# Homes of buffers by 2048 bytes, and six rows of down weights expanded beside the last output products

**Trace summary.** The page is one execution under the profiler, slowest core; times in us unless marked ns, Lnnn a source line. Parts: engine busy times, 40 slices in busy tenths (PEclk is TensorE's granted clock), DMA queues, the critical chain, the costliest instruction groups (busy, mean ns, idle before and its releaser), DMA issues.

```text
span 1051.3 us, 16707 instructions
## 1 busy us (share of the span) xinstructions
PE 1027.3 (98%) x5668; PEld 803.4 (76%) x5668; DVE 833.6 (79%) x1550; ACT 519.8 (49%) x895; POOL 229.2 (22%) x193
## 2 busy tenths in 40 slices
PE   6999999999999999999999999999999999999995
PEld 3777787778787877557788888888888888888884
DVE  6575887887788769679978878878888789788787
ACT  4556354425442545465555365374464564653532
POOL 0000202200220012334521321312312313213122
PEclk9999999999999999999999999999999999999998
DMA  9712312322222224344301030030210210200202
GB/s 346 278 58 91 131 61 92 120 74 89 93 79 90 73 72 150 111 170 166 121 1 41 1 131 2 23 110 1 91 40 1 90 40 1 91 1 4 88 1 80
DMA packets 29796, 86.76 MB, mean 83 GB/s; under 512 B 5268, under 2 KB 6804, under 8 KB 24344
## 3 DMA queue, kind: packets, MB, share of 16 engines
q1 hardware_dynamic: 27416, 72.61, 20.4%
q0 software_dynamic: 1008, 7.34, 1.7%
q10 hardware_dynamic: 1296, 5.86, 1.4%
HBM read 63.17 MB, written 22.63 MB: 82 GB/s over the span
## 4 chain that ended last, share of the span: by engine, by line
PE 92%; DVE 4%; issue 2%; DMA 1%; ACT 1%; SPq 0%; DVEq 0%; ACTq 0%
PE bank L116 81%; PE bank L1296 3%; PE bank L1967 1%; PE bank L1144 1%; PE bank L1134 1%; PE bank L1123 1%; PE bank L1336 1%; DMA down_scale<-in_down_scales 1%; DVE acc L1902 1%; PE bank L1224 1%; PE bank L1111 1%; DMA wmod_sb<-in_wmod 1%; DVE h_lo L757 0%; DVE h_hi L756 0%; PE bank L1274 0%
## 5 line engine op out<-in xcount | busy, mean ns | idle before, releaser
L1902 DVE SCALAR_TENSOR_TENSOR acc<-bank,scale,acc 128x512 f32<-128x512 f32 x528 | 368.4, 744 | 93.1 <-PE bank L116 93.1
L116 PE MATMUL bank<-h_hi,gu_w 128*128 128x512 f32 x704 | 281.6, 400 | 1.3 <-DVE acc L1902 1.2
L116 PE MATMUL bank<-h_lo,gu_w 128*128 128x512 f32 x704 | 276.9, 393 | 0.0
L116 PE MATMUL bank<-down_w,hid_hi 128*128 128x512 f32 x704 | 217.6, 390 | 0.2
L1669 POOL TENSOR_TENSOR hid_lo<-gate,hid_hi 128x512 fp32r<-128x512 f32 x87 | 112.7, 1295 | 389.5 <-ACT hid_hi L1739 389.5
L1768 ACT ACTIVATE acc<-bank,scale 128x512 f32<-128x512 f32 x176 | 119.2, 683 | 117.8 <-PE bank L116 117.7
L116 PEld LDWEIGHTS bank<-h_hi,gu_w 128*128 128x128 f32 x704 | 132.0, 187 | 35.7 <-DVE acc L1902 5.3
L116 PEld LDWEIGHTS bank<-down_w,hid_hi 128*128 128x128 f32 x704 | 131.6, 188 | 31.6 <-issue 2.2
L116 PEld LDWEIGHTS bank<-h_lo,gu_w 128*128 128x128 f32 x704 | 132.2, 188 | 30.7 <-issue 0.2
L116 PE MATMUL bank<-down_w,hid_lo 128*128 128x512 f32 x352 | 139.1, 395 | 0.0
L1739 ACT ACTIVATE hid_hi<-gate 128x512 fp32r<-128x512 f32 x87 | 55.1, 633 | 154.0 <-DVE gate L1885 151.5
(11 more groups left out here) (195 smaller groups left out, 1599.4 us busy)
## 6 DMA issues: line engine op xcount, KB each, us to landing
x_in<-x_after_attention SPq DMA_DIRECT2D x8, 1028.0 KB, 4.9
x_in<-in_x SPq DMA_DIRECT2D x8, 1024.0 KB, 5.0
x_res<-x_after_attention SPq DMA_DIRECT2D x7, 1028.0 KB, 6.2
x<-in_x SPq DMA_DIRECT2D x7, 1024.0 KB, 5.4
out<-o_sb POOLq DMA_DIRECT2D x7, 1024.0 KB, 8.8
words<-in_gu_down_words SPq DMA_DIRECT2D x22, 256.0 KB, 2.7
gate_up_values<-words SPq DMA_DIRECT2D x22, 256.0 KB, 2.0
gu_w<-gate_up_values SPq DMA_DIRECT2D x11, 512.0 KB, 8.0
```

The lines of the kernel that those rows point to most:

```text
L116: last = nc.tensor.matmul(out, stationary, moving, start=start_first and i == 0, stop=stop_last and i == len(parts) - 1)
L1902: nc.vector.scalar_tensor_tensor(acc[s][u][:], part[(2 * g + u) % 4][:], scale[:, u, f, g:g + 1], acc[s][u][:], ALU.mult, ALU.add).then_in ...
```

**Timings so far.**

- time, median of 3: 1052.91 us (1052.22 to 1053.72)
- the profiled execution: 1052.97 us, span 1051.3 us
- PE busy: 1027.3 us (98%), 5668 matmuls
- PEld busy: 803.4 us (76%)
- DVE busy: 833.6 us (79%)
- ACT busy: 519.8 us (49%)
- POOL busy: 229.2 us (22%)
- chain that ended last: PE 92%, DVE 4%, issue 2%, DMA 1%, ACT 1%
- gate_up matmuls, h_hi and h_lo by gu_w: 704 of 400 ns, 704 of 393 ns
- down matmuls, down_w by hid_hi and hid_lo: 704 of 390 ns, 352 of 395 ns

**Reference program.**

```python
x = L0_attn_x
mod = (_silu(L0_c) @ L0_wmod).reshape(L0_c.shape[0], 6, 1, -1)
sa, ca, ga, sb, cb, gb = (mod[:, 0], ..., mod[:, 5])
ga, gb = ...                      # sign kept, magnitude at least 0.25
h = _layernorm(x) * (1 + ca) + sa
x = x + ga * _L0_attn_ref(h, wq, bq, wk, bk, wv, bv, wo, bo)
h = _layernorm(x) * (1 + cb) + sb
x = x + gb * _L0_ffn_ref(h, gate_up_packed, gate_up_scales, down_packed, down_scales)

# attention: Q, K = elu(.) + 1; out = Q (K^T V) / (Q sum(K)) for each head, then @ wo.T + bo
# MLP:
w_gu = _dequant_fp4(gate_up_packed, gate_up_scales, 128)      # 2816 x 512
w_down = _dequant_fp4(down_packed, down_scales, 128)          # 512 x 1408
h = silu(gate) * up
y = einsum(h, w_down); y = y / sqrt(mean(y * y) + 1e-6)
```

**Change tried.** Declarations are moved so that buffers lie elsewhere: a gap of 32 bytes between the two input buffers is dropped, v_sb (three times 2112 bytes) goes behind h_hi and h_lo, and in the MLP 32 bytes go in ahead of gu_w and out of the gap behind its group. By that h_hi and h_lo agree modulo 2048 bytes with wk, wv and wq, and those of the MLP with gu_w. Apart from that the rows 0 to 5 of the down weights are expanded during the last output products (the unpacking of 2 to 5 stands ahead of the four last outputs on VectorE, the parts of ScalarE among its means and squares); rows 6 to 10 are expanded in rounds 0, 1, 5, 8 and 9 of the first block. The fetches are reordered to fit: the words of rows 2 to 7 come ahead of the gate and up weights of rounds 3 to 10, which were those of 4 to 10. New waits keep apart buffers that now overlap.

```diff
--- before.py
+++ after.py
@@ -207,14 +207,13 @@
     weights = {n: (sb(f"{n}_hi", [P, KC, D], F32R), sb(f"{n}_lo", [P, KC, D], F32R)) for n in ("wk", "wv", "wq")}
     wq, wk, wv = weights["wq"], weights["wk"], weights["wv"]
     x_in = [sb("x_in0", [P, TT, D])]
-    sb("x_in_gap", [P, TT * XW - TT * D])
     x_in.append(sb("x_in1", [P, TT, D]))
     h_full = [sb(f"h_full{i}", [P, TOK]) for i in range(2)]
     k_in = sb("k_in", [P, D])
     k_sb = [sb(f"k_sb{i}", [P, D]) for i in range(3)]
-    v_sb = [sb(f"v_sb{i}", [P, HEADS, VW]) for i in range(3)]
     words = [sb(f"words{i}", [P, D], I32) for i in range(2)]
     h_hi, h_lo = sb("h_hi", [P, KC, TOK], F32R), sb("h_lo", [P, KC, TOK], F32R)
+    v_sb = [sb(f"v_sb{i}", [P, HEADS, VW]) for i in range(3)]
     q_exp = [sb(f"q_exp{i}", [P, TOK]) for i in range(2)]
     bk_all = sb("bk_all", [P, D])
     bv_all = sb("bv_all", [P, D])
@@ -368,6 +367,8 @@
     LAST = BATCH - 1
     LAST_TILES = [(LAST - 1, 1), (LAST, 0), (LAST, 1)]
 
+    EXPAND_AT = {(0, 3): 0, (1, 1): 1, (1, 3): 2, (2, 0): 3, (2, 1): 4, (2, 2): 5}
+
     def x2_tile(e, j):
         return x2_last if (e, j) == (LAST, 1) else x2[j]
 
@@ -702,8 +703,8 @@
                     for t in range(TT - 1 if i == 2 else TT):
                         last_mean(act, i, t)
                         last_square(act, i, t)
-                    if i == 0:
-                        then["start"]()
+                        if (i, t) in EXPAND_AT:
+                            then["expand"](EXPAND_AT[i, t])
 
         rounds(act, emit)
 
@@ -1090,6 +1091,7 @@
             for t in range(2, TT):
                 last_take_o(LAST, 0, t)
             for t in range(TT):
+                then["unpack"](2 + t)
                 last_take_o(LAST, 1, t)
 
         def emit(b, e, more):
@@ -1454,12 +1456,13 @@
         return ctx.enter_context(nc.semaphore(name))
 
 
+    sb("line_gap", [P, 8])
     gu_w = sb("gu_w", [P, FC, KC, 2, P], F32R)
     down_scale = [sb(f"down_scale{i}", [P, D], F16) for i in range(2)]
     sum_sq = sb("sum_sq", [P, TT])
     work = [sb(f"rms_work{i}", [P, TT])[:] for i in range(3)]
     rms = sb("rms", [P, TT])
-    sb("weights_gap", [P, (12 - FC) * GU - D - 5 * 8])
+    sb("weights_gap", [P, (12 - FC) * GU - D - 6 * 8])
     x_in = sb("x2_in", [P, TT, XW])
     xn = sb("xn", [P, TT, D])
     h_full = [sb(f"h2_full{i}", [P, TOK]) for i in range(2)]
@@ -1517,6 +1520,8 @@
         return (par * FC + f) % 2
 
     LAG = 2
+    FIRST_DOWN = 6
+    LATER_DOWN = {0: 6, 1: 7, 5: 8, 8: 9, 9: 10}
     NORM_AT = 0
     TURN_AT = 4
 
@@ -1572,20 +1577,18 @@
 
         def load_more():
 
-            for f in range(2, 4):
+            for f in range(2, FIRST_DOWN + 2):
                 load_words(f)
             sp.wait_ge(att["o_product"], BATCH * JB * TT)
-            for f in range(4, FC):
+            for f in range(3, FC):
                 load_values(f)
-            for f in range(4, 7):
-                load_words(f)
 
         def load_weights():
 
             for u in range(2):
                 sp.wait_ge(att["values_saved"][u], 16 * FC)
             sp.wait_ge(att["k_product"], BATCH * JB * TT)
-            for f in range(4):
+            for f in range(3):
                 load_values(f)
             sp.wait_ge(att["q_ready"], BATCH * JB * KC)
             sp.wait_ge(att["k_biased"], BATCH * JB * TT)
@@ -1607,7 +1610,7 @@
             load_in(1, 0)
 
         def blocks():
-            for f in range(7, FC):
+            for f in range(FIRST_DOWN + 2, FC):
                 load_words(f)
             for j in range(JB):
                 sp.wait_ge(att["x2_stored"][j], 16 * (BATCH + 1))
@@ -1655,12 +1658,12 @@
         def emit(n, par, last):
             first = isinstance(n, int) and n == 0
             if first:
-                for f in range(2):
+                for f in range(FIRST_DOWN):
                     expand_full(f)
                     expand_low(f)
             for f in range(FC):
-                if first and f + 2 < FC:
-                    expand_full(f + 2)
+                if first and f in LATER_DOWN:
+                    expand_full(LATER_DOWN[f])
                 q = n * FC + f
                 s = slot(par, f)
 
@@ -1668,8 +1671,8 @@
                     pool.wait_ge(hid_hi_ready, q + 1)
                     nc.gpsimd.tensor_tensor(hid_lo[s][:], gate[s][:], hid_hi[s][:].bitcast(F32),
                                             ALU.subtract).then_inc(hid_ready, 1)
-                if first and f + 2 < FC:
-                    expand_low(f + 2)
+                if first and f in LATER_DOWN:
+                    expand_low(LATER_DOWN[f])
                 if 0 <= f - gate_at(last) < TT and not first:
                     finish_out(n - 1, f - gate_at(last))
                     if f - gate_at(last) == TT - 1:
@@ -1691,6 +1694,8 @@
             if f == 0:
                 act.wait_ge(att["m_product"], BATCH * KC)
                 act.wait_ge(att["ga_bo_ready"], BATCH + 1)
+            if f == 2:
+                act.wait_ge(att["spread_read"], BATCH * JB * KC)
             if f == 8:
                 act.wait_ge(att["x2_stored"][1], 16 * (BATCH + 1))
             nc.scalar.activation(down_w[:, f, 0, :], down_full[:], ACT.Copy).then_inc(down_hi_ready, 1)
@@ -1702,6 +1707,8 @@
                 wait(act, turned, n * KC)
                 if isinstance(n, int) and n == 0:
                     act.wait_ge(att["turned"], BATCH * JB * KC)
+            if t == TT - 1 and isinstance(n, int) and n == 0:
+                act.wait_ge(att["h_ready"], BATCH * JB * KC)
             nc.scalar.activation(xn[:, t, :], x_in[:, t, 0:D], ACT.Identity,
                                  bias=x_in[:, t, D + 1:D + 2], scale=x_in[:, t, D:D + 1]).then_inc(xn_ready, 1)
 
@@ -1748,9 +1755,6 @@
             nc.scalar.activation(h_full[c % 2][:], part[FIRST_TURNS[c]][:], ACT.Identity,
                                  bias=mod_now[:, 2 * KC + c:2 * KC + c + 1],
                                  scale=mod_now[:, 3 * KC + c:3 * KC + c + 1]).then_inc(h_full_ready, 1)
-
-        def start():
-            expand(0)
 
         def emit(n, par, last):
             first = isinstance(n, int) and n == 0
@@ -1776,8 +1780,8 @@
                     modulate(n + 1, f - TURN_AT, 0, 1 - par)
                 if f > 0 or not first:
                     hidden_hi(q - 1, 1 - s)
-                if first and f + 1 < FC:
-                    expand(f + 1)
+                if first and f - 1 in LATER_DOWN:
+                    expand(LATER_DOWN[f - 1])
                 if not first:
                     if f == LAG - 1:
                         for t in range(TT - 1):
@@ -1808,7 +1812,7 @@
             for t in LAST_BY_ACT:
                 store_last(act, t)
 
-        return dict(start=start, normalize=normalize, modulate=modulate_first,
+        return dict(expand=expand, normalize=normalize, modulate=modulate_first,
                     blocks=lambda: pairs(act, emit, finish))
 
     def vector(dve):
@@ -1909,8 +1913,8 @@
                             att["last_chain"](dve, step)
                     if g == 1 and not (first and f == 0):
                         product(q - 1, 1 - s)
-                if first and f + 2 < FC:
-                    unpack(f + 2)
+                if first and f in LATER_DOWN:
+                    unpack(LATER_DOWN[f])
                 if not last and TURN_AT <= f < TURN_AT + KC:
                     split(n + 1, f - TURN_AT, 1 - par)
                 if not first and 0 <= f - gate_at(last) < TT:
```

**Effect.** The edit saved 1.2% of the run time.

| | before | after |
|---|---|---|
| time, median | 1053.24 us (1052.22 to 1053.72) | 1040.7 us (1040.34 to 1041.5) |
| ratio to before | | 0.9883 (95% interval 0.9871 to 0.9895) |
| span of the profiled execution | 1051.3 us | 1039.2 us |

The account below looks back on a forecast made before the run. TensorE was taken to set the end, never idle from about 500 us and nearly always busy in attention. 1052.9 less 6.4 us (3.5 gate_up, 2.9 projections), MLP start cancelling, gave 1046.5 us, range 1036 to 1056.

Parts of the forecast that it names:

- in-step operands are faster: Gate_up products and projections: operands at the same place modulo 2048 bytes shorten the interval between matmuls, 6.4 us won in all.
- The size per matmul: Gate_up products of the MLP and attention projections: 0.0025 us won on each, 3.5 us over 1408 gate_up products.
- The attention term: Attention projections: 0.0025 us won on each of 1152 by operands in step, 2.9 us in all.
- The start of the MLP: First MLP rounds: 1 us back from unpackings moved off; last attention outputs: 1 us lost to late words; the two cancel.
- The strongest other side: Whole kernel: interval independent of place, and fetches of words 4 and 5 hold VectorE about 4 us, passed to TensorE: 1057 us.

**Why the prediction was right in its direction and half the size.**

**The cause of the 12 us is where the buffers lie, and it acts on some 2500 matmuls, if not on all alike.** TensorE loads the weights of the next matmul while the moving operand of the present one streams (weight loads are busy for 76% of the span, matmuls for 98%). Where the place of gu_w, the gate and up weights, agrees with that of h, which streams, a 128x128 by 128x512 matmul of a steady MLP block follows the one before it after 227 ns; in the kernel before, with gu_w 32 bytes off, after 231 to 235 ns where gu_w is loaded. With the declarations moved and nothing else (beside what that needs) the kernel took 1041.09 us of 1052.91, ratio 0.9889; with the expansion of the down weights moved and every buffer in its old place it took 1051.48 us, ratio 0.9988. A steady block of the MLP took 71.8 us in the first and 72.7 us in the second, against 72.8 us before and 71.8 us with both. TensorE was busy without a pause from about 510 us to the last down product, so there all of it reached the end; in the first 26 us of the MLP, where VectorE sets the pace, nothing was won.

**That in-step operands are faster was right, and part of what it was read from was good evidence.** The forecast held a down group, whose operands already agreed, against a gate_up group and a group of q products. The q products gave 232.5 ns against 230 ns, and that was real evidence. The gate_up groups gave little: one took 0.92 us for four, the same 230 ns as the down products, and only others like this one 0.94 us, 235 ns (start us, us; the next down product starts at 702.82):

```profile
701.88 0.40 PE L116 MATMUL bank<-h_hi,gu_w 128*128 128x512 f32 x1
...
702.59 0.39 PE L116 MATMUL bank<-h_lo,gu_w 128*128 128x512 f32 x1
```

Stronger evidence stood in the same trace unused: the output products of attention (m by qn, four buffers of 8192 bytes one behind the other, hence at one place modulo 2048) ran at 227 ns in the median in the kernel before already, and still do.

**The size per matmul was wrong: 2.5 ns assumed, 5.5 ns measured on gate_up.** 0.96 us less per steady block, over its 176 gate_up matmuls, is 5.5 ns; over all 1408 it is 7.7 us where the forecast had 3.5. The mistake was the way the groups were cut. In the kernel before the time between the starts of two matmuls goes by the weights that are loaded in it, those of the *next* matmul. The three intervals of a down group, start to start, were 227, 227 and 235 ns: the third one loads gu_w. The four of a gate_up group were 233, 234, 231 and 227: the last one loads hid. Each group holds one interval of the other kind, so the averages (230 and 231 ns) hide most of a gap of 6 to 8 ns. Times printed to 10 ns over windows of 0.7 and 0.9 us did the rest.

**The attention term was too small as well, and for a mixed reason.** 2.9 us were forecast from 1152 projections at 2.5 ns. From the first projection to the first gate_up product 3.8 us were won between the two profiled kernels (433.96 to 430.13 us), 3.3 ns each; two more traces with the new places of attention gave 428.9 us and one with the old ones 434.5 us, so that up to 5.7 us may be due to it. Key and value products went from 234 to 227 ns in the median, but in most of their groups the first five to ten intervals stay at 224 to 236 ns before they settle at 227. With the old places none of these groups settles: the intervals go round between 230 and 236 ns to the end. Of the twelve q groups right behind a spread product (recip_diag by sel_rows, whose places lie 640 bytes, or 128 modulo 256, off the projections'), five ran at 227 ns from the second interval on, while six took 232 ns each on average over the twelve products. Why a group needs several matmuls to settle, and some more than others, isn't explained by these runs.

**The start of the MLP: both terms were wrong and small.** The forecast took 1 us back in the first rounds, since four unpackings leave VectorE, and booked 1 us for words that arrive late among the last outputs, from a row of 7.8 us that was a fetch of scales. Neither showed: the last 64 matmuls of the output products, with the spread products among them, take 28.0 us up to the first gate_up product in both kernels (from 425.55 us before, from 421.97 us after), and from there to the transposes for the second block 26.1 us pass in both (26.0 and 26.2 us with only one half of the change). There VectorE still has two unpackings in the first two rounds, and its accumulations. What the expansion did bring is later in the first block, 1.3 us (73.31 for 74.66 us up to the transposes for the third block with the old places, 72.52 for 73.79 us with the new ones): the wait for the scales of a row behind the stores, 7.8 us in the chain of the kernel before and 7.7 us with only the buffers moved, is gone where the expansion is moved. Alone it brought 1.4 us. On top of the moved buffers the two medians, taken in different runs, differ by 0.4 us, which is less than their spread, so that its worth there is not shown.

**The strongest other side, that the interval doesn't depend on the place, is excluded.** With gate and up weights at eleven distances from h in one kernel, and nothing else moved, the interval between gate_up products follows the distance: 227 ns at 0, 256, 512 and 1024 bytes, 231 to 233.5 ns at 32, 64, 96, 128, 160, 192 and 384. That words fetched late hold VectorE for some 4 us, which was the other half of that side, didn't come either: with the moved expansion alone the kernel took 1051.48 us.

**What the interval goes by is still open in part.** In the kernel before it was long only where gu_w was loaded. With gu_w at the seven slow distances the interval in which hid is loaded behind a gate_up product is long too (230 to 235 ns), though hid agrees with all that streams. So a slow load can slow its neighbours, and the count of slow intervals is not simply that of the weights out of step. Nor do h and down_w, both at one place, tell whether weights must agree with the running stream or with their own. The spread products hint at the running one: their own operands agree with each other and not with the projections', and in the kernel after the interval from a q product to one, and from one to a q product, is 232 ns in the median.

**It is the distance and not a place's own alignment.** In attention wk stays where it was, 32 bytes past a multiple of 64, while h, the weights of the key and value products, moves from a multiple of 64 to 32 past one, and the intervals fall from 234 to 227 ns. In the MLP gu_w moves the other way, from 32 past to a multiple of 64, and they fall as well. What the two cases have in common after the change is only that the weights agree with what streams.

The Trainium skill, in "TensorE: Matmul & The Clock Gate", section "Step-by-step: what each phase is for", gives TensorE two independent read ports into SBUF and says that "Loading the next tile's weights doesn't steal SBUF read bandwidth from the running matmul." As far as the interval tells, that holds here only where the places agree: 227 ns against 231 to 235 ns elsewhere, with the same loads. The measurement decides. That the two reads collide in SBUF is a reading of this, and no run here looks inside; what is shown is the dependence on the distance.

**What to carry to other kernels.**

Where TensorE is busy throughout, place the buffer of the weights and that of the moving operand at the same address modulo 256 bytes (enough at the eleven distances tried); each small buffer between them (a gap of 32 bytes, a tile of 2112) can break it, and here it cost 5.5 ns on each of 1408 matmuls. Sort the intervals by what runs and by what is loaded next, over hundreds of matmuls, before you average. A table of intervals by pair of neighbours shows in the kernel before which buffer is out of step.

**What the runs showed of the hardware that was not expected.**

- The interval of back-to-back 128x128 by 128x512 products is 227 ns at distances of 0, 256, 512 and 1024 bytes between weights and moving operand, and 231 to 233.5 ns in the median at the seven others tried. A round of 28 takes 6.35 us in step, 6.47 us at 32 bytes and 6.51 us at 64, 96 and 384.
- Operands in step do not give 227 ns at once: in most groups of key and value products the first five to ten intervals lie between 224 and 236 ns, and only then come 227 ns. Of the q groups behind a spread product some took 232 ns each on average (12 in 2.78 us), others 227 ns from the start (11 intervals in 2.50 us). This stays open.
- Declarations, with one wait on ScalarE and one load that comes later, and no matmul more or less, moved a kernel of 1053 us by 1.1%.
